# The last weight tile of a masked attention product: float32 matmul or three matmuls of halves

### What is the reference?

```python
x = x + xattn(layernorm(x), ctx)                 # stage 1: fake-quantised product
# stage 2:
w_masked = weight * elem_mask                    # 2048 x 2048, blocks of 32 x 32 on or off
x = x + einsum('bsk,nk->bsn', layernorm(x), w_masked)
# stage 3:
h = silu(ln(x) @ gate_w.T) * (ln(x) @ up_w.T)    # ternary weights, 7168 hidden
x = x + h @ down_w.T
```

### Which lines change?

The last tile, k = 15, joins `SPLIT`. `xt_hi` and `xt_lo` hold 14 tiles in place of 13. ScalarE makes `w_hi` and VectorE `w_lo` of tile 15, TensorE does three float32r matmuls a bank for it, and the last of them ends the bank's sum.

```diff
--- before.py
+++ after.py
@@ -32,7 +32,7 @@
 CTX_TILES = B * KT
 ATT_TILES = 2 * KT
 LATE = 1
-SPLIT = range(2, KT - 1)
+SPLIT = range(2, KT)
 CHUNKS = FT // 4
 DOWN_TILES = NB * CHUNKS
 HALF = FT // 2
@@ -481,7 +481,7 @@
                 if k in SPLIT:
                     for xs, ws in ((xt_hi, w_hi), (xt_lo, w_hi), (xt_hi, w_lo)):
                         last = nc.tensor.matmul(out, xs[:, k - SPLIT.start, rows], ws[:, k % 2, cols],
-                                                start=False, stop=False)
+                                                start=False, stop=k == KT - 1 and ws is w_lo)
                     return last
                 return nc.tensor.matmul(out, xt32[:, k, rows], raw[:, (2 * k + 1) % RAW, cols],
                                         start=k == 0, stop=k == KT - 1)
@@ -769,6 +769,7 @@
             for k in range(KT - 4, KT - 1):
                 mask_sum(k + 1, (k + 1) // 4, (k + 1) % 4)
                 weights_high(k, k % 4, False)
+            weights_high(KT - 1, 3, False)
 
             for j in range(NB):
                 if j == NB - 1:
@@ -1059,8 +1060,8 @@
                     dve.wait_ge(last_half_in, 16)
                 mask_weights(2 * m + 1, NBLK // 2, NBLK)
 
-            def split_tile(k, round, m):
-                masked_tile(k, round, m)
+            def split_tile(k, round, m, in_halves=False):
+                masked_tile(k, round, m, in_halves)
                 for h in range(2):
                     half = slice(h * D // 2, (h + 1) * D // 2)
                     dve.wait_ge(w_hi_ready, k * 2 - (2 * SPLIT.start - 1 - h))
@@ -1089,7 +1090,7 @@
                     split_tile(i * 4 + m, i, m)
             for k in range(KT - 4, KT - 1):
                 split_tile(k, k // 4, k % 4)
-            masked_tile(KT - 1, KT // 4 - 1, 3, in_halves=True)
+            split_tile(KT - 1, KT // 4 - 1, 3, in_halves=True)
 
 
             def t1(n):
```

### What does the profiler show before the change?

The page is one execution under the profiler, slowest core; times in us unless marked ns, Lnnn a source line. Parts: engine busy times, 40 slices in busy tenths (PEclk is TensorE's granted clock), DMA queues, the critical chain, the costliest instruction groups (busy, mean ns, idle before and its releaser), DMA issues.

```text
span 736.5 us, 11429 instructions
## 1 busy us (share of the span) xinstructions
PE 684.3 (93%) x4640; PEld 491.5 (67%) x4640; DVE 557.1 (76%) x648; ACT 291.0 (40%) x401; POOL 114.0 (15%) x175
## 2 busy tenths in 40 slices
PE   0649879999999899999999999999999999999997
PEld 0315334887768788888888888888886444444443
DVE  3777978998889877776777677767789998585247
ACT  1869977777354423233323232323254232100000
POOL 0001000001302332123212321232010212121200
PEclk9878998999999999999999999999999999999999
DMA  7999997999955999999999999998891898999971
GB/s 288 419 376 400 422 420 299 381 422 362 226 94 85 210 211 183 176 194 162 159 177 195 160 162 174 194 159 153 162 184 30 149 187 162 207 191 235 183 144 57
DMA packets 50530, 161.21 MB, mean 219 GB/s; under 512 B 4784, under 2 KB 5040, under 8 KB 42032
## 3 DMA queue, kind: packets, MB, share of 16 engines
q0 software_dynamic: 38528, 88.09, 66.0%
q1 hardware_dynamic: 11952, 72.42, 24.2%
HBM read 246.47 MB, written 2.10 MB: 338 GB/s over the span
## 4 chain that ended last, share of the span: by engine, by line
PE 79%; DVE 11%; ACT 6%; issue 2%; DMA 1%; SPq 0%; DVEq 0%; ACTq 0%
PE bank L540 41%; PE bank L621 22%; PE bank L483 9%; ACT q L702 3%; PE bank L432 3%; PE bank L486 3%; DVE conv L974 1%; PE bank L425 1%; DVE stats L910 1%; DMA small<-in_x_zp 1%; DVE ring L1110 1%; DVE hid_a L1206 1%; DVE L L928 1%; DVE X L994 1%; ACT q L687 1%
## 5 line engine op out<-in xcount | busy, mean ns | idle before, releaser
L540 PE MATMUL bank<-xc,ring 128*128 128x256 f16 x2016 | 222.7, 273 | 2.3 <-ACT quad L797 2.3
L540 PEld LDWEIGHTS bank<-xc,ring 128*128 128x128 f16 x2016 | 197.2, 98 | 25.8 <-issue 3.1
L540 PE MATMUL bank<-xc,ring_odd 128*128 128x256 f16 x1024 | 113.9, 273 | 0.6 <-DVE ring_odd L1113 0.6
L540 PEld LDWEIGHTS bank<-xc,ring_odd 128*128 128x128 f16 x1024 | 100.1, 98 | 12.4 <-DVE ring_odd L1113 0.9
L432 PE MATMUL bank<-conv,xt 128*128 128x512 f16 x256 | 60.7, 400 | 17.4 <-DVE conv L974 17.4
L702 ACT ACTIVATE q<-raw,small 128x2048 uint8<-128x2048 f32 x32 | 64.0, 2083 | 0.1
L432 PEld LDWEIGHTS bank<-conv,xt 128*128 128x128 f16 (+1 forms) x256 | 25.9, 102 | 50.7 <-issue 24.3
L393 POOL DMA_DIRECT2D ring<-in_down x56 | 30.5, 547 | 163.9 <-PE bank L621 142.6
L354 POOL DMA_DIRECT2D ring<-in_gate x28 | 20.3, 726 | 218.0 <-PE bank L540 105.2
L621 PE MATMUL bank<-ring,hid_a 128*128 128x512 f16 x224 | 49.1, 379 | 1.1 <-DVE ring L1279 1.0
L621 PE MATMUL bank<-ring,hid_c 128*128 128x512 f16 x224 | 49.7, 379 | 0.0
(11 more groups left out here) (134 smaller groups left out, 946.8 us busy)
## 6 DMA issues: line engine op xcount, KB each, us to landing
raw<-in_ctx SPq DMA_DIRECT2D x32, 1024.0 KB, 10.5
ring<-in_down POOLq DMA_DIRECT2D x56, 512.0 KB, 7.3
raw<-in_mask_t SPq DMA_DIRECT2D x16, 1024.0 KB, 11.6
raw<-in_w_t SPq DMA_DIRECT2D x15, 1024.0 KB, 9.6
ring<-in_gate POOLq DMA_DIRECT2D x28, 512.0 KB, 10.2
ring<-in_up POOLq DMA_DIRECT2D x28, 512.0 KB, 13.0
ring_odd<-in_gate POOLq DMA_DIRECT2D x26, 512.0 KB, 10.8
ring_odd<-in_up POOLq DMA_DIRECT2D x26, 512.0 KB, 12.9
```

The costliest lines, as they stand in the source:

```text
L540: last = nc.tensor.matmul(to[:, g * 2 * P:(g + 1) * 2 * P], w_block(n, x, p)[:, g, k, :], xc[:, c, k, :, :].rearrange("p h r -> p (h r)"), ...
```

### How long did it take before?

| | us |
|---|---|
| median of 3 runs | 739.89 (739.76 to 740.47) |
| profiled execution | 738.26 |
| its span | 736.5 |
| PE busy | 684.3 (93%) |
| DVE busy | 557.1 (76%) |
| ACT busy | 291.0 (40%) |
| L483, three float32r groups of 104 | 43.9, 40.6, 40.5 |

### Faster or slower?

The edit hardly moved the run time (+0.32%).

| | before | after |
|---|---|---|
| median, 16 runs each (us) | 740.00 (738.62 to 741.01) | 742.36 (740.66 to 743.54) |
| ratio to before | | 1.0032, 95% interval 1.0023 to 1.0040 |
| profiled execution (us) | 738.26 | 741.77 |
| its span (us) | 736.5 | 740.0 |

What follows compares the result with a forecast made beforehand. The prediction took VectorE's run after row tile 0's last matmul to set the end: normalisation 1.2 us later, TensorE's 1.4 us lost in idle time, up to 0.1 us from wider x splits, giving 741.1 us, range 740.2 to 742.1.

Steps and rivals of the forecast that it cites:

- The terms of the sum: End of stage 2: normalisation some 1.2 us later, TensorE's 1.4 us into idle time, up to 0.1 us from wider x splits.
- back-to-back statistics: VectorE's four statistics after the weight difference: sums nearly ready, run at 0.60 us each, to 206.05 against 204.88 before.
- TensorE's gain: Tile 15's eight products: 0.86 us a bank becomes 0.68, saving 1.4 us that goes into idle time before the transposes.
- The waits that were feared: TensorE waiting for the last low half (200.3 against 200.5 us) and tile 4's: two waits of 0.4 us, giving 741.9 us.
- a loss of over 0.2%: Whole kernel slower by over 0.2%, argued from late low halves of the last tile and tile 4; chance 0.43.
- The step that failed: Chain from the normalisation to 226.56 us, VectorE and ScalarE: does not get the 1.2 us back; sum +1.2 us.
- The range: Whole kernel's time: 740.2 to 742.1 us around a forecast of 741.1 us.

### Why the prediction came out too low

**The main cause.** The loss is VectorE's serial run at the end of stage 2. Before, its first feed-forward weight difference (2.2 us) lay in the time in which VectorE waited for TensorE's last sums. The two subtractions for tile 15 took that place; the difference and the statistics came one behind the other, and the normalisation, on which all that follows hangs, came later. With the difference left out, and the rest of the change kept, the kernel took 1.0000 of the time of before (interval 0.9988 to 1.0012), against 1.0032 with it.

**The terms of the sum that were right.** The forecast said that ScalarE's copy of tile 15 is released one tile, 5.44 us, after that of tile 14, and that the difference therefore starts at 201.43 in place of 198.76 us. In the profile of the changed kernel everything stands 1.18 us later from the first weight tiles on. With this taken off, the difference started at 202.59 - 1.18 = 201.41. The back-to-back statistics were to end at 206.05, 1.2 us late. From the long float32 products of tiles 0 and 1 to the first products of feed-forward tile 0 that VectorE releases it was 1.22 us more than before. With the halves made and TensorE's products left as float32, it was 1.25 us more.

**TensorE's gain.** It was sized at 1.4 us and said to go into idle time. Both held. Up to the transposes, with six of the eight banks done, TensorE was through 1.07 us sooner than before while the normalisation came 1.24 us later, and its idle time there grew from 0.30 to 2.61 us; from the start of the transposes to the end of stage 2's products, with the other two banks, it needed 4.61 in place of 4.93 us. With the new products alone and no halves made, the kernel was 0.7 us faster (0.9984, interval 0.9974 to 0.9994). In the changed kernel nothing of that is left.

**The waits that were feared.** The argument for a larger loss was that TensorE would wait for the low halves of tile 15 and of tile 4. It did not: between 195 and 262 us the changed kernel's matmuls wait only for the normalisation (3.8 us), the ScalarE copy (2.3 us) and a feed-forward sum (0.5 us), and the chain from the float32 products to tile 14 keeps its length of 82.67 us. It was close: VectorE went on to the second low half of tile 15 at 201.46 us, and TensorE began with the tile at 201.68. The forecast gave 0.43 to a loss of over 0.2%; the loss came, but not for the reason given, so that part of it was luck.

**The step that failed.** The sum stopped at the products of feed-forward tile 0 and took it that 1.2 us there is 1.2 us at the end; what follows was put at nothing without a reason. The medians differ by 2.4 us (1.7 to 3.0 by the interval), just above the range. In the profile of the changed kernel 0.92 us more came in behind a gap of 2.25 us in which TensorE waits for ScalarE: the granted clock was 0.67 from 256 to 258 us and 0.50 from 258 to 260, at full level before the gap. The gap is there before the change too, as long and behind the same full load, without that fall in either of two profiles. All three profiles with VectorE late and the gap open (the changed kernel, the one with only the halves made, and one in which GpSimd filled a tile with zeros) have the fall; four with an earlier chain (the kernel before twice, new products alone, difference left out) have none. The Trainium skill, page "TensorE: Matmul & The Clock Gate", section "HAM oscillation — how this bites in real kernels", tells of waits for a DMA, longer than this gap, behind each of which TensorE starts at a low clock. The trace shows the same behind this shorter wait for ScalarE in three of seven profiles and not in the other four.

The clock of all timed runs points the same way. By the profile one such fall takes 0.0022 off a run's mean granted clock. A mean of 0.985 or more stands in 18 of 64 runs of the kernel before and in none of 33 runs of the three kernels with the fall in their profiles; with matmuls put into the gap, the changed kernel has it again in 5 of 22.

**What stays open.** Matmuls put into the gap took about 1 us off the changed kernel (1.0032 to 1.0018), which leaves it 1.1 us above the kernel before, about the 1.24 us that its chain shows. But they also took 0.7 us off the kernel before (0.9990, interval 0.9981 to 0.9999), although its mean clock did not rise by it (0.9837 and 0.9835), and the two filled kernels still differ by about 2 us, with an uncertainty of about 1 us. Of the 2.4 us, 1.2 us are shown in the chain. That the rest is clock lost more often after the gap fits the profiles and the clocks of the runs, and the timings alone do not show it. Why the fall comes more often when the chain is late is not shown either: the gap and the load before it are the same. It does go with VectorE's delay: leaving the difference out removed all of the loss.

**The range.** It took no account of how much executions of one kernel differ: the 16 runs of each kernel spread over 2.4 and 2.9 us. The long float32 products began at 117.6 to 117.9 us in three profiles of the kernel before and its filled variant, and at 117.7 to 119.5 us in seven of the changed kernel and its variants. The work ahead of them is the same in all; whether the change has a part in this is not shown. If it cost the 1.18 us of the two profiles every time, the kernel with the new products alone could hardly have been 0.7 us faster than before, with its chain only 0.68 us shorter.

### What carries over to other kernels?

A faster matmul, here on an engine that is 93% busy, was worth nothing because the engines that feed it had to do more in the one stretch where they had slack. Look at what the helper engine does in its idle time there: here 2.2 us of work for the next stage were hidden in it, and 2.3 us of new work pushed them onto the path. Follow a delay past the point where the engines meet again, to the waits of the main engine that come behind it. And before a range is set, look at how far executions of one kernel differ: here by more than the whole change was worth.

### What did the runs show of the hardware?

- A bank's three float32r matmuls of 128 x 512 start 0.68 us apart from the next three (0.227 us each). A float32 product of the same size has two records that start 0.43 us apart, 0.86 us a product. The 3.03 us from the first of four such products to the next float32r one (200.51 to 203.54 before) seem to be less, but that float32r product was followed only after 0.64 us in place of 0.23 (204.18). The same step stands behind the float32 products of tiles 0 and 1 in both kernels (129.63 to 130.27 us in the changed one); behind tile 15 only the kernel before has it.
- VectorE stood still under a GpSimd fill: the operation of 0.19 us took 2.82 us, 196.75 to 199.57, while the fill ran from 195.95 to 199.51. The subtraction that was under way when the fill began kept its length (2.36 us for its pair). The Trainium skill, page "SBUF — State Buffer", section "Who interferes with whom", says that a `tensor_scalar` can take the port pair that VectorE shares with GpSimd, and that the later of the two then waits until the other has finished. The trace agrees with it in the order and the length of the wait; that the operation took the shared pair is not seen in it.
